# Cross-attention and spiking FFN on one core: the opening's order is changed

### Which function is being tuned?

```
n   = layernorm(x)
Q   = n @ wq.T + bq ;  K = ctx @ wk.T + bk ;  V = ctx @ wv.T + bv      # per head
a   = softmax(Q K.T / 4) V                                             # per head
x   = x + a @ wo.T + bo
h   = square(relu(layernorm(x) @ W_fc.T))                              # 256 -> 1024
y   = h @ W_proj.T                                                     # 1024 -> 256
out = x + (spikes of a 5-step leaky integrate-and-fire driven by y) / 5
```

### Which lines change?

Stage by stage: w_v is split into high and low parts at u = -15 (before: -13 and -12). The rows of ones are set in the first K buffer alone and copied to the two others by DMA. The second group's V comes two quarters earlier; its ctx_lo is made on VectorE just after the first group's v_rest, and no longer on GpSimd. The second and third groups' normalisation and transposes come later by up to five quarters, the second Q one quarter later, with separate leads for the rest and the third part. The statistics of groups 1 to 7 are taken one group at a time. The row-maximum rows of the first two batches are stored by ScalarE's DMA queue instead of SyncE's. The bias product, its addition and the addition of the bias to X move two quarters later, and the split of w_fc four.

```
-    T_V, T_XB = -10, 1
+    T_V, T_XB = -10, 3
-    LEAD_X, LEAD_QK = [0, -2], [0, 1]
-    T_STATS1, T_DEV1, T_ONES, T_WO = [-17, -9, 2, 5], [-15, -8, 6], [-10, -6], -2
-    STATS1 = [(GB, 2 * GB), (2 * GB, B // 2), (B // 2, B - 2 * GB), (B - 2 * GB, B)]
-    DEV1 = [(GB, 2 * GB), (2 * GB, B // 2), (B // 2, B)]
-    T_FC, T_PROJ = -4, 1
+    LEAD_NORM, LEAD_XT, LEAD_V = [0, -5, -4], [0, -5, -4], [0, 2]
+    LEAD_QK, LEAD_REST, LEAD_PART_C = [[0, 0], [0, 1]], [[0, 1], [0, 1]], [[0, 2], [0, 1]]
+    T_STATS1, T_DEV1, T_WV, T_WO = [-17, -5, -1, 4, 12, 20, 28], [-15, -4, 0, 7, 15, 23, 31], -15, -2
+    STATS1_LOAD = [1, 2, 2, 3, 3, 3, 3]
+    T_FC, T_PROJ = 0, 1
...
 SyncE, after the loads
+            sp.wait_ge(k_ones_done, 1)
+            for b in range(1, QKB):
+                sp.dma_start(K[ROWS:ROWS_M, b, :, :], K[ROWS:ROWS_M, 0, :, :]).then_inc(k_ones_copied, 16)
...
-                if n is not None:
+                if n is not None and n >= GB:
...
 GpSimd
-                if g is not None:
+                if g is not None and g != 1:
                     pool.wait_ge(ctx_hi_done, g + 1)
...
-                if u == T_ONES[0]:
-
-                    ones_of_k(1, (dev1_done, 2))
-                if u == T_ONES[1]:
-
-                    ones_of_k(2, (v_c, 1))
...
 ScalarE
                     copy(m_rows[:, n % 2, :], p_t_bf[0:PARTS * H, 0:S]).then_inc(mcopy_done, 1)
+                    if n < GB:
+                        act.wait_ge(mcopy_done, n + 1)
+                        act.dma_start(Q[ROWS:ROWS_M, 0, :, S * n:S * (n + 1)], m_rows[:, n % 2, :]).then_inc(mrow_in, 16)
...
-                if u == T_QK[0]:
+                if u == T_WV:
                     split_hi("v", 0)
...
 VectorE
                             V[:, g % VB, :, :, 0:DH], ALU.subtract).then_inc(v_r, 1)
-                if u == T_WO + 2:
+                    if g == 0:
+
+                        dve.wait_ge(ctx_hi_done, 2)
+                        dve.wait_ge(v_done, 1)
+                        nc.vector.tensor_tensor(ctx_lo[:, :, :], ctx_raw[:, :, :], ctx_hi[:, :, :].bitcast(F32),
+                                                ALU.subtract).then_inc(ctx_lo_done, 1)
+                if u == T_WO + 4:
...
-                for i in range(len(STATS1)):
-                    if u == T_STATS1[i]:
-                        dve.wait_ge(x_in[(1, 2, 3, 3)[i]], 16)
-                        statistics(*STATS1[i])
-                        if i != 2:
-                            aggregate(*DEV1[min(i, 2)])
+                for g in range(1, G):
+                    if u == T_STATS1[g - 1]:
+                        dve.wait_ge(x_in[STATS1_LOAD[g - 1]], 16)
+                        statistics(GB * g, GB * (g + 1))
+                        aggregate(GB * g, GB * (g + 1))
...
-                if u == T_QK[0] + 1:
+                if u == T_WV:
                     split_lo("v", 0)
...
 TensorE
-                if u == T_WO + 1:
+                if u == T_WO + 3:
 
                     pe.wait_ge(w_in["o"], 16)
                     pe.wait_ge(bias_wide_done, 1)
```

More of the change, by code:

```diff
@@ L254, in xattn_ffn_program @@
         ident_step, ident_done = sem("ident_step"), sem("ident_done")
-        k_ones_done, v_ones_done = sem("k_ones_done"), sem("v_ones_done")
+        k_ones_done, k_ones_copied, v_ones_done = sem("k_ones_done"), sem("k_ones_copied"), sem("v_ones_done")
         norm_step = sem("norm_step")
@@ L324, in _ @@
                 for kind in range(KINDS):
-                    g = lead_at(u, T_QK[kind] + 2, LEAD_QK)
+                    g = lead_at(u, T_QK[kind] + 2, LEAD_QK[kind])
                     if g:
@@ L393, in deviation, with ones_of_k @@
                 nc.gpsimd.tensor_scalar(t, t, -1.0, None, ALU.mult).then_inc(done, 1)
-            def ones_of_k(b, before):
-                pool.wait_ge(*before)
-                rows = K[ROWS:ROWS_M, b, :, :].rearrange("p h t -> p (h t)").bitcast(F32)
+            def ones_of_k():
+                pool.wait_ge(v_ones_done, 1)
+                rows = K[ROWS:ROWS_M, 0, :, :].rearrange("p h t -> p (h t)").bitcast(F32)
                 two_ones = float(np.array([0x3f803f80], np.uint32).view(np.float32)[0])
                 nc.gpsimd.memset(rows, two_ones).then_inc(k_ones_done, 1)
-                pool.wait_ge(k_ones_done, b + 1)
+                pool.wait_ge(k_ones_done, 1)
             nc.gpsimd.memset(exponent[:, :], -0.5).then_inc(exponent_done, 1)
@@ L412, in _ @@
             nc.gpsimd.memset(V[:, :, :, :, PARTS * DH:VW], 1.0).then_inc(v_ones_done, 1)
-            ones_of_k(0, (v_ones_done, 1))
+            ones_of_k()
             pool.wait_ge(exponent_done, 1)
@@ L444, in _ @@
                                             ALU.subtract).then_inc(ctx_lo_done, 1)
-                g = group_at(u, T_V + 3)
+                g = lead_at(u, T_V + 3, LEAD_V)
                 if g is not None:
@@ L460, in _ @@
                 for kind in range(KINDS):
-                    g = lead_at(u, T_QK[kind] + 2, LEAD_QK)
+                    g = lead_at(u, T_QK[kind] + 2, LEAD_PART_C[kind])
                     if g:
@@ L466, in _ @@
                                                 parts[:, kind, 1, :, :], ALU.subtract).then_inc(qk_c[kind], 1)
-                if u == T_ONES[0]:
-                    ones_of_k(1, (dev1_done, 2))
-                if u == T_ONES[1]:
-                    ones_of_k(2, (v_c, 1))
[L473 to L476, removed]
+                for g in range(1, G):
+                    if u == T_DEV1[g - 1]:
+                        pool.wait_ge(aggr1_done, GB * (g + 1))
+                        deviation(0, GB * g, GB * (g + 1), dev1_done)
                 g = group_at(u, T_DEV2)
@@ L522, in _ @@
                 for kind in range(KINDS):
-                    g = lead_at(u, T_QK[kind] + 1, LEAD_QK)
+                    g = lead_at(u, T_QK[kind] + 1, LEAD_QK[kind])
                     if g:
@@ L526, in _ @@
                         copy(parts[:, kind, 1, :, :], qk_rest[:, kind, :, :]).then_inc(qk_b[kind], 1)
-                g = group_at(u, T_V + 2)
+                g = lead_at(u, T_V + 2, LEAD_V)
                 if g is not None:
@@ L553, in _ @@
                 for kind in range(KINDS):
-                    g = lead_at(u, T_QK[kind], LEAD_QK)
+                    g = lead_at(u, T_QK[kind], LEAD_QK[kind])
                     if g is not None:
@@ L569, in _ @@
                                                  bias=bias_qk[:, C * kind + m:C * kind + m + 1]).then_inc(qk_a[kind], 1)
-                g = group_at(u, T_V)
+                g = lead_at(u, T_V, LEAD_V)
                 if g is not None:
@@ L582, in _ @@
                     copy(x2_hi[:, :, :], p_t[:, :].rearrange("p (c t) -> p c t", c=C)).then_inc(xt2_hi, 1)
-                g = lead_at(u, T_XT, LEAD_X)
+                g = lead_at(u, T_XT, LEAD_XT)
                 if g is not None:
@@ L596, in _ @@
                     copy(m_rows[:, n % 2, :], p_t_bf[0:PARTS * H, 0:S]).then_inc(mcopy_done, 1)
-                g = lead_at(u, T_NORM1, LEAD_X)
+                    if n < GB:
+                        act.wait_ge(mcopy_done, n + 1)
+                        act.dma_start(Q[ROWS:ROWS_M, 0, :, S * n:S * (n + 1)], m_rows[:, n % 2, :]).then_inc(mrow_in, 16)
+                g = lead_at(u, T_NORM1, LEAD_NORM)
                 if g is not None:
-                    act.wait_ge(dev1_done, (1, 2, 3, 3, 4)[min(g, 4)])
+                    act.wait_ge(dev1_done, g + 1)
                     if g:
@@ L728, in _ @@
                                             att_hi[:, :, :].bitcast(F32), ALU.subtract).then_inc(ot_lo, 1)
-                g = group_at(u, T_V + 1)
+                g = lead_at(u, T_V + 1, LEAD_V)
                 if g is not None:
@@ L742, in _ @@
                 for kind in range(KINDS):
-                    g = lead_at(u, T_QK[kind] + 1, LEAD_QK)
+                    g = lead_at(u, T_QK[kind] + 1, LEAD_REST[kind])
                     if g:
@@ L766, in _ @@
                                                    op1=ALU.add).then_inc(fin_done, 1)
-                g = lead_at(u, T_XT + 1, LEAD_X)
+                g = lead_at(u, T_XT + 1, LEAD_XT)
                 if g is not None:
@@ L853, in _ @@
                         pe.wait_ge(mrow_in, 16 * (n + 1))
-                        if k == 0 and g < QKB:
-                            pe.wait_ge(k_ones_done, g + 1)
+                        if i == 0:
+                            pe.wait_ge(k_ones_done, 1)
+                        if i == GQ:
+                            pe.wait_ge(k_ones_copied, 16 * (QKB - 1))
                     if i:
```

### What does the profiler show before the change?

The page is one execution under the profiler, slowest core; times in us unless marked ns, Lnnn a source line. Parts: engine busy times, 40 slices in busy tenths (PEclk is TensorE's granted clock), DMA queues, the critical chain, the costliest instruction groups (busy, mean ns, idle before and its releaser), DMA issues.

```text
span 262.6 us, 6268 instructions
## 1 busy us (share of the span) xinstructions
PE 237.2 (90%) x2388; PEld 220.5 (84%) x2388; DVE 188.2 (72%) x368; ACT 150.1 (57%) x294; POOL 134.3 (51%) x209
## 2 busy tenths in 40 slices
PE   6669789977779799999999999999899999999990
PEld 6569579976769799999999999999799999999980
DVE  5478877879597674768896889787969848753516
ACT  3654646546574857485748574757566566345430
POOL 6548537779568364636583658375545615020000
PEclk9979999999999999999999999999999999999998
DMA  6693605642341404130414040514010010010111
GB/s 201 190 349 101 171 15 177 151 122 79 85 109 38 121 25 123 43 100 25 122 42 142 22 122 2 146 32 113 2 42 4 0 44 0 2 41 0 44 40 40
DMA packets 22398, 21.19 MB, mean 81 GB/s; under 512 B 3040, under 2 KB 22112, under 8 KB 22368
## 3 DMA queue, kind: packets, MB, share of 16 engines
q1 hardware_dynamic: 22368, 20.79, 27.3%
HBM read 7.47 MB, written 2.10 MB: 36 GB/s over the span
## 4 chain that ended last, share of the span: by engine, by line
PE 74%; DVE 18%; issue 4%; ACT 2%; POOL 1%; POOLq 0%; DVEq 0%
PE p_y L907 19%; PE p_g L825 6%; PE p_mm L825 6%; PE p_g L826 5%; PE p_g L827 5%; PE p_mm L826 5%; PE p_mm L827 5%; PE p_s L1014 4%; PE p_st L870 4%; PE p_t L834 3%; DVE row_max L722 3%; PE p_o L1036 2%; PE p_st L866 2%; PE p_o L1038 2%; DVE prob L781 2%
## 5 line engine op out<-in xcount | busy, mean ns | idle before, releaser
L907 PE MATMUL p_y<-w_proj_raw,h_act 128*128 128x256 f32 x240 | 58.8, 384 | 0.0
L422 POOL TENSOR_TENSOR prob<-prob 128x512 f16<-128x512 f32 x32 | 38.7, 1208 | 37.8 <-ACT prob L506 37.8
L722 DVE TENSOR_REDUCE row_max<-p_s 128x4 f32<-128x512 f32 x52 | 35.6, 684 | 17.9 <-PE p_s L1014 17.2
L506 ACT ACTIVATE prob<-p_st 128x512 f32<-128x512 f32 x64 | 38.1, 595 | 16.4 <-PE p_st L866 8.3
L907 PEld LDWEIGHTS p_y<-w_proj_raw,h_act 128*128 128x128 f32 x240 | 43.2, 190 | 4.6
L825 PE MATMUL p_g<-x_hi,w_fc_hi 128*128 128x256 f32 x128 | 39.3, 307 | 0.0
L826 PE MATMUL p_g<-x_lo,w_fc_hi 128*128 128x256 f32 x128 | 36.1, 282 | 0.0
L827 PE MATMUL p_g<-x_hi,w_fc_lo 128*128 128x256 f32 x128 | 36.1, 282 | 0.0
L546 ACT ACTIVATE h_act<-p_g 128x512 f32<-128x512 f32 x32 | 19.0, 595 | 29.1 <-PE p_g L827 29.1
L781 DVE TENSOR_TENSOR prob<-prob 128x512 f16<-128x512 f32 x32 | 26.7, 834 | 0.0
L825 PEld LDWEIGHTS p_g<-x_hi,w_fc_hi 128*128 128x128 f32 x128 | 24.3, 190 | 0.3
(11 more groups left out here) (131 smaller groups left out, 629.1 us busy)
## 6 DMA issues: line engine op xcount, KB each, us to landing
K<-parts SPq DMA_DIRECT2D x42, 128.0 KB, 2.4
Q<-parts SPq DMA_DIRECT2D x42, 128.0 KB, 2.4
ctx_raw<-ctx_t SPq DMA_DIRECT2D x8, 256.0 KB, 2.5
out<-X SPq DMA_DIRECT2D x7, 256.0 KB, 2.1
X<-x SPq DMA_DIRECT2D x1, 1024.0 KB, 7.4
w_fc_raw<-wfc_t SPq DMA_DIRECT2D x1, 1024.0 KB, 9.4
w_proj_raw<-wproj_t SPq DMA_DIRECT2D x1, 1024.0 KB, 8.3
X<-x SPq DMA_DIRECT2D x2, 256.0 KB, 3.6
```

What stands on the lines that cost most here:

```text
L422: nc.gpsimd.tensor_tensor(prob_lo[:, i % PB, :], prob[:, i % PB, :], prob_hi[:, i % PB, :], ALU.subtract).then_inc(plo_pool_done, 1)
L506: nc.scalar.activation(prob[:, i % PB, :], p_st[:, :], ACT.Exp, scale=SCALE).then_inc(exp_done, 1)
L722: nc.vector.tensor_reduce(row_max[:, n % 3, HQ * q:HQ * (q + 1)], scores(i), AX.X, ALU.max).then_inc(max_done, 1)
L907: return nc.tensor.matmul(y_bank(g, k), h_act[:, buf, j, S * k:S * (k + 1)], W_raw["proj"][:, 2 * i + j, :], start=2 * i + j == 0 and (k = ...
```

### How fast was the old version?

| | |
|---|---|
| time, median of 3 runs | 265.39 us (264.63 to 267.4) |
| the profiled execution, its own time | 264.44 us |
| its span in the profile | 262.6 us |
| TensorE matmul busy | 237.2 us, 90% of the span |
| VectorE busy | 188.2 us, 72% |
| ScalarE busy | 150.1 us, 57% |
| GpSimd busy | 134.3 us, 51% |
| chain that ended last | TensorE 74%, VectorE 18%, issue 4%, ScalarE 2% |

### Did it help?

The edit cost 1.2% of the run time.

The changed kernel took 268.46 us (median of 4 runs, 267.55 to 269.9) against 265.01 us for the kernel before: a ratio of 1.0125, interval 1.0082 to 1.0168. It is slower. The profiled execution took 267.55 us, its span is 265.7 us (before: 262.6).

A forecast was written before the change was run, and what follows sets the result against it. TensorE was taken as full from 96 us, with work before that waiting in turn on VectorE, GpSimd and TensorE. Gains of about 2, 1 and 1 us less 0.6 made 3.4 of 265.39: 262.0 us, range 258.6 to 264.9.

The forecast's parts named there:

- the VectorE work added: Cost term: ctx_lo and several moved pieces fall on the busy VectorE, 0.6 us taken off the gains.
- The gains: Savings before 96 us: about 2 us w_v wait, 1 ctx_lo and bias product together, 1 statistics.
- Splitting w_v earlier: Opening: TensorE's 2.2 us wait for the low part of w_v before the first V product goes, about 2 us.
- ctx_lo and the bias product together: Opening: second K product's 0.9 us wait and bias product's 1.5 us wait and 1.10 us on the chain; gain 1 us.
- The statistics: Fill, chain at 50 us: statistics 1.29 and aggregations 0.64 us, about half with two batches at a time; gain 1 us.
- The gain kept to the end: From 96 us the matrix engine is always busy, so a start moved earlier should be kept to the end.
- The strongest way to a slower kernel: VectorE sets the pace from 20 us, opening's gain becomes row-maximum waits, extra ctx_lo adds 0.7 us: 266.1; slower 0.08.

### Why was the prediction wrong?

**The cause of the loss.** The change moves GpSimd's addition of the bias to X by two quarters (T_XB from 1 to 3). There it starts just ahead of VectorE's scaling of the attention by the inverse sums, which must then wait for it: 1.50 us where the kernel before has 0.41. Later it lengthens the spike counting (1.22 us at 189 us, 0.98 with the addition back), and since GpSimd is free earlier, its own subtraction of low parts gets ahead of VectorE's, which then takes 1.49 us in place of 1.03. What waits behind them on VectorE is what TensorE needs next: qk_rest, row maxima, the attention sums. With only this addition put back, the changed kernel took 264.86 us, ratio 0.9955 to the kernel before, in place of 268.46 and 1.0125; with only this addition moved in the kernel before, that took 269.51 us, ratio 1.0115. By the medians the move is worth 3.6 us both ways (the first pair comes from two sets of runs, in which the kernel before took 265.86 and 265.01 us; by the ratios it is 4.5 and 3.1 us), the whole of the measured loss of 3.45 us.

**The step that failed.** The prediction put the cost side at 0.6 us for "the VectorE work added", meaning the ctx_lo subtraction and pieces that fall on a busy engine. It counted work that changes engine, and gave no price to an instruction that stays on its engine but runs at another time: the addition of the bias to X, at nothing there, was worth 3.6 us. In the profile after, VectorE is busy 6.9 us more: of the groups that grew, the low-part subtraction went from 26.7 to 30.0 us, the scaling from 10.4 to 12.2 and the w_fc low parts from 2.7 to 4.2, with the same counts; the ctx_lo subtraction is only 0.7. (Not all of that is due to the addition, nor does all of it stand on the chain: with the addition back, VectorE was still busy 190.3 us, before 188.2.)

**The gains, counted at 4 us: too high as well.** Without the moved addition the rest of the change brought 1.0 us (264.86 us against 265.86 for the kernel before), so 262.0 would have been missed even then. The earlier w_v split alone brought 1.9; all the other moves together show no gain, and the difference between the two is not clear of the noise (ratios 0.9955, 0.9927 to 0.9982, and 0.9932, 0.9897 to 0.9968).

**Splitting w_v earlier, counted at 2 us: right, mis-sized a little.** Alone in the kernel before it brought 1.9 us by the medians (263.68 against 265.54) and 1.1 us by the start times of ScalarE's exponentials, of which 0.8 was left at the end. Some 1.3 us of the 2.2 us of waiting became waits for xn and for Q_first.

**ctx_lo and the bias product together, counted at 1 us: nothing measurable for the bias product.** That the product stood on the chain of waits before the first transposed score product (p_st) was taken as a gain from moving it. But it is 1.03 us of TensorE work, and behind the first p_st TensorE was busy 11.96 of 12 us in the kernel before:

```profile
36.00:48.00 12.00, 11.96 (x142) 11.37 (x141) 8.98 (x18) 7.35 (x15) 8.94 (x16) 1.00 0.52 146
```

Moved there, it costs the same again, and a 0.5 us wait of the third K product for the bias addition came on top. A lead of 2.24 us at the first exponential was a lag of 0.08 at the fourth; these two make 1.5 of the 2.3 us, and the rest wasn't isolated. The lower granted clock of the changed kernel's profile from 30 to 36 us (0.72) isn't needed for it: with the addition to X back the clock was 1.00 there, and the lead went from 2.73 us to a lag of 0.05. With the addition to X back, the kernel took 264.65 us with the bias product in its old place and 264.86 in the new one. The ctx_lo wait did fall, from 0.9 to 0.4 us; it had no run of its own.

**The statistics, counted at 1 us: not found.** With the old pieces back, the changed kernel took 268.23 us, within the uncertainty of 268.46. In the changed kernel's chain of waits, other VectorE work, the w_fc low parts (1.22 us for one piece) among it, stands in the place of the four statistics.

**The gain kept to the end: right.** In the three profiled kernels without the moved addition, what the exponentials lead or lag by at quarter 20 they still do at quarter 44, to within 0.01 us; TensorE is full there. But the claim speaks of what is gained before 96 us. It doesn't protect against a loss later, and losses of 0.70 and 1.05 us came at some 190 and 211 us.

**The strongest way to a slower kernel** in the prediction named VectorE as the limit but put the loss at 0.7 us and in the opening, 266.1 us in all; VectorE was the limit, at four places from 62 us on, for another reason. That it came nearer to the measured time than the forecast did is not credit for its mechanism.

**What stays open.** The exponentials fall back by 0.35 us at quarter 45, with the addition put back too: there VectorE starts qk_rest 0.32 us after it was free, with no wait that the profile shows, and TensorE waits 0.49 us for it, where the kernel before has no such wait. Which of the moves does this wasn't isolated. Of the 1.05 us lost at quarter 59, 0.48 us also stays with the addition put back, and in the kernel before with only the w_v split moved: GpSimd's subtraction of low parts starts 0.08 us ahead of VectorE's, which takes 1.56 us, where in the kernel before VectorE's came first and took 0.76.

### What carries over to other kernels?

When an instruction of GpSimd is moved, look up in the trace what VectorE runs in the quarter where it lands: here those with two SBUF operands were lengthened by up to 1.1 us, and a maximum that reads PSUM was not. Work that leaves the chain of waits is a gain only if it lands where its engine has room; ask for the busy share of the stretch that receives it. Put a term into the sum for each moved constant of a schedule, the unimportant-looking ones too.

### What did the runs show of the hardware?

VectorE's scaling, which has two SBUF operands, was held until GpSimd's addition ended. In the eight profiles the two meet in 14 places, and in each the scaling ends 0.27 to 0.30 us after the addition does: where the addition had started 0.05 us ahead the scaling took 1.49 to 1.50 us, where it had started 1.05 us ahead 0.50 to 0.52, and where it was nearly over 0.41 to 0.42, as alone. So the loss depends on how the two happen to meet.

TensorE's granted clock can make more of such a loss. In the kernel before with only the addition moved, TensorE waited 2.69 us for qk_rest (before: 1.72); the clock was at 0.50, its level of 1.2 GHz, from 67 to 75 us, the first matmul behind the wait took 0.55 us where it takes 0.36, and the exponentials fell back by 4.3 us within two quarters. In the changed kernel's profile the same wait of 2.57 us left the clock at 1.00, and they fell back by 0.86; with the addition put back it was 1.59 us. The profiled run of the changed kernel is the fastest of its four (267.55 us); the two slowest (268.98 and 269.90) had a mean granted clock of 0.979, the others 0.987. So the profile of the changed kernel alone shows the smaller form of the loss.
